# The table pass of a two-layer graph network, its VectorE work reordered by pairs and its TensorE work moved one group nearer

**Profiler page.** One profiled execution on the slowest core, in us unless ns is written; L12 is line 12 of the kernel. 1 busy time (PEld: TensorE's weight loads), 2 busy tenths in 40 slices (PEclk: granted clock), 3 DMA queues, 4 the chain that ended last, 5 costly groups with the idle time before them and its releaser, 6 DMA issues.

```text
span 1071.9 us, 13481 instructions
## 1 busy us (share of the span) xinstructions
PE 669.1 (62%) x3369; PEld 447.5 (42%) x3369; DVE 755.6 (70%) x2588; ACT 456.2 (43%) x1311; POOL 759.7 (71%) x796
## 2 busy tenths in 40 slices
PE   1355566666666666755539999989896554455430
PEld 1232334434434433433338878777773222222210
DVE  3468688788688788778988888888857555555540
ACT  1233556656656656566527566666552000000000
POOL 5777777777777777776177777777705777777775
PEclk9878877867777868778859999999999566666755
DMA  5735555455555555554324444444424344444520
GB/s 146 230 111 150 150 145 151 150 152 139 160 154 140 161 154 140 159 154 119 127 53 141 136 139 123 141 136 117 143 89 136 119 146 136 138 140 139 159 76 33
DMA packets 65044, 145.52 MB, mean 136 GB/s; under 512 B 17994, under 2 KB 19009, under 8 KB 64054
## 3 DMA queue, kind: packets, MB, share of 16 engines
q1 hardware_dynamic: 39734, 96.46, 28.0%
q0 software_dynamic: 25088, 47.56, 17.5%
q10 hardware_dynamic: 144, 0.63, 0.2%
HBM read 109.79 MB, written 64.26 MB: 162 GB/s over the span
## 4 chain that ended last, share of the span: by engine, by line
POOL 32%; DVE 30%; issue 18%; DMA 11%; PE 7%; ACT 1%; POOLq 0%; DVEq 0%; ACTq 0%
POOL out_dram L556 14%; POOL xs L488 11%; DVE xn L718 7%; POOL xd L488 7%; DMA xd<-in_x_dram,idx_dst 6%; DVE bst L664 5%; DVE run L759 3%; DMA out_dram<-aux,idx_out 3%; PE bank L972 2%; DVE hd L878 2%; DVE newton L675 2%; DMA xs<-table,idx_y 2%; DVE rstd L675 2%; DVE big L765 1%; PE bank L1067 1%
## 5 line engine op out<-in xcount | busy, mean ns | idle before, releaser
L556 POOL DMA_INDIRECT out_dram<-aux,idx_out x196 | 192.6, 983 | 91.9 <-issue 55.1
L488 POOL DMA_INDIRECT xs<-table,idx_y x196 | 186.1, 950 | 75.6 <-issue 54.3
L488 POOL DMA_INDIRECT xs<-in_x_dram,idx_src x196 | 187.1, 955 | 66.0 <-issue 59.9
L488 POOL DMA_INDIRECT xd<-in_x_dram,idx_dst x196 | 190.4, 972 | 59.7 <-issue 59.1
L972 PE MATMUL bank<-ident,xn 128*128 128x128 f32 x588 | 95.0, 305 | 152.9 <-ACT big L1198 85.8
L664 DVE BATCH_NORM_STATS2 bst<-xs 128x6 f32<-128x128 f32 x392 | 84.5, 279 | 108.7 <-DMA xd<-in_x_dram,idx_dst 107.3
L972 PEld LDWEIGHTS bank<-ident,xn 128*128 128x128 f32 x588 | 74.0, 155 | 194.4 <-issue 106.1
L1114 PE MATMUL bank<-big,wp 128*128 128x512 f32 x98 | 78.4, 894 | 100.5 <-DVE bank L944 100.1
L1028 PE MATMUL bank<-hs,wp 128*128 128x512 f32 x98 | 86.4, 979 | 77.2 <-DVE run L759 74.2
L718 DVE TENSOR_SCALAR xn<-xs,mean,rstd 128x128 f32<-128x128 f32 x392 | 110.8, 364 | 1.8
L960 DVE SCALAR_TENSOR_TENSOR aux<-bank,sm,xd 128x512 f32<-128x512 f32 x49 | 36.7, 749 | 105.8 <-DMA out_dram<-aux,idx_out 105.8
(11 more groups left out here) (140 smaller groups left out, 1357.5 us busy)
## 6 DMA issues: line engine op xcount, KB each, us to landing
out_dram<-in_x_dram SPq DMA_DIRECT2D x48, 512.0 KB
table<-xs SPq DMA_DIRECT2D x49, 256.0 KB, 2.2
table<-big SPq DMA_DIRECT2D x49, 256.0 KB, 4.4
xd<-table SPq DMA_DIRECT2D x49, 256.0 KB, 2.7
xn<-exps_dram SPq DMA_DIRECT2D x45, 256.0 KB, 3.4
aux<-in_src_dram SPq DMA_DIRECT2D x49, 200.0 KB
aux<-in_eaT_dram SPq DMA_DIRECT2D x49, 128.0 KB
xs<-in_x_dram,idx_src POOLq DMA_INDIRECT x196
```

Source lines behind the costliest of these rows:

```text
L488: pool.indirect_dma_start(tile(buf, u, j), None, source, bass.IndirectOffsetOnAxis(ap=index[:, c:c + 1], axis=0)).then_inc(done[u], 16)
L556: pool.indirect_dma_start(out, bass.IndirectOffsetOnAxis(ap=idx_out[:, c:c + 1], axis=0), tile(aux, u, j), None, bounds_check=last_row, oo ...
```

**Old kernel.**

- median of 3 runs: 1073.43 us (1072.67 to 1073.74)
- profiled execution: 1073.51 us, span 1071.9 us
- TensorE busy: 669.1 us, 62%
- VectorE busy: 755.6 us, 70%
- ScalarE busy: 456.2 us, 43%
- GpSimd busy: 759.7 us, 71%
- granted clock of TensorE, mean: 0.796 of full speed

**Reference program.**

```python
h = jnp.maximum(_layernorm(x, axis=-1), 0.0)
x = x + _L0_gnn_ref(h, ...)            # concat(xi, xj - xi) @ W + b, segment_max, relu
h = jnp.maximum(_layernorm(x, axis=-1), 0.0)
# second layer, row = src, col = dst
alpha = concat(x_proj[row], x_proj[col], edge_proj) @ W_att + b_att   # softmax over all edges
m = gelu(concat(x[row], x[col], edge_attr) @ W_m1 + b_m1)
m = gelu(m @ W_m2 + b_m2)
out = zeros.at[col].add(softmax(alpha) * (m @ W_m3 + b_m3))
x = x + out
```

**Modification.** VectorE now takes the statistics of both groups of a pair, the links, and then normalizes and spreads the first and at once the second group; the last three groups go through all four steps singly. One chain for the first layer's rows (`chain_y(LAST - 5)`) moves behind the first pair. TensorE does `first_b(n)`, `turn_g_b(n - 1)` and `second_b(n - 1)` in the round of `turn_b(n)`, where it did them for n-1 and n-2; ScalarE's order follows.

```diff
             def links_b(n):
                 for _ in norm_links(n // 2 % 2, 0, TPG):
                     pass
-                if n == 1:
-                    chain_y(LAST - 5)
...
-            for n in range(0, LAST - 1):
-                if n >= 2:
-                    applies_b(n - 2)
-                    spread_b(n - 2)
+
+            for n in range(0, LAST - 2):
                 stats_b(n)
                 if n % 2:
                     links_b(n)
-
-
-            links_b(LAST - 2)
-            applies_b(LAST - 3)
-            spread_b(LAST - 3)
-            applies_b(LAST - 2)
-            stats_b(LAST - 1)
-            links_b(LAST - 1)
-            spread_b(LAST - 2)
-            applies_b(LAST - 1)
-            stats_b(LAST)
-            links_b(LAST)
-            spread_b(LAST - 1)
-            applies_b(LAST)
-            spread_b(LAST)
+                    applies_b(n - 1)
+                    spread_b(n - 1)
+                    applies_b(n)
+                    spread_b(n)
+                if n == 1:
+                    chain_y(LAST - 5)
+            for n in range(LAST - 2, G):
+                stats_b(n)
+                links_b(n)
+                applies_b(n)
+                spread_b(n)
...
-            for n in range(0, LAST):
+            for n in range(0, G):
                 turn_b(n)
-                turn_y_b(n + 1)
-                if n >= 2:
-                    turn_g_b(n - 2)
+                if n < LAST:
+                    turn_y_b(n + 1)
                 if n >= 1:
-                    first_b(n - 1)
-                if n >= 2:
-                    second_b(n - 2)
-            turn_g_b(LAST - 2)
-            first_b(LAST - 1)
-            second_b(LAST - 2)
-            turn_b(LAST)
-            turn_g_b(LAST - 1)
-            second_b(LAST - 1)
-            first_b(LAST)
+                    turn_g_b(n - 1)
+                first_b(n)
+                if n >= 1:
+                    second_b(n - 1)
             turn_g_b(LAST)
...
-            for n in range(0, LAST):
+            for n in range(0, G):
                 relu_b(n)
-                copy_y_b(n + 1)
+                if n < LAST:
+                    copy_y_b(n + 1)
                 norm_y_b(n + 2)
-                if n >= 2:
-                    keep_g_b(n - 2)
                 if n >= 1:
-                    gelu1_b(n - 1, 0)
-                    gelu1_b(n - 1, 1)
-                if n >= 2:
-                    gelu2_b(n - 2)
...
+                    keep_g_b(n - 1)
+                gelu1_b(n, 0)
+                gelu1_b(n, 1)
+                if n >= 1:
+                    gelu2_b(n - 1)
```

**Estimate beforehand.** GpSimd's gathers were taken to bound the table pass, unchanged at about 10.05 us per pair. Only the end of the pass was to shorten, by 4 to 5 us, giving likeliest 1068.9 us, range 1066.5 to 1072.5.

**Outcome.** New time over old: 1.0076, so slower.

The changed kernel took 1080.97 us (median of 8 runs, 1079.94 to 1082.02), the kernel before 1072.82 us beside it (8 runs). The ratio is 1.0076, 95% interval 1.0065 to 1.0087: slower by about 8.2 us. The forecast was 1068.9 us.

The account below looks back on a forecast made before the run.

Parts of the forecast that it names:

- the size of the ReLU's wait: In TensorE's queue, the first product waits for its own group's ReLU: about 0.3 us per group, 9.4 us per pair.
- GpSimd keeps 10.05 us per pair: Table pass: GpSimd's gathers set the pace, so the steady part keeps about 10.05 us per pair.
- The tail is 4 to 5 us shorter: End of the table pass: last first product follows the last scan at once; logits complete near 795.4, 4 to 5 us sooner.
- The way to slower: Table pass: burst leaves TensorE two waits per pair, 0.4 us over GpSimd's pace, 24 pairs, 1079 us; chance of slower 0.11.

**Why the prediction was wrong.**

**The main cause.** The change put the first product of a group into the same round of TensorE's queue as the transposes of that group, so it waits for ScalarE's ReLU of its own group. The first product starts 1.63 us after the first transpose, and only 0.88 us of that is filled with transposes. The 0.75 us left over makes a group 5.24 us on TensorE (561.10 to 802.31 for 46 groups), where before the pass went at GpSimd's 5.02 us (562.91 to 793.84). That is 46 x 0.224 = 10.3 us. In the first ten of these groups a third set of transposes fills 0.44 us more of the wait, and a group takes the same 5.24 us: the loop through the ReLU sets the time, not TensorE's work. With the wait covered by four matmuls that do not need the ReLU, and nothing else altered, the kernel took 1067.3 us instead of 1081.0 us and the pair fell from 10.5 to 10.0 us.

**The step that failed: the size of the ReLU's wait.** The prediction named this wait but put it at 0.3 us per group, 9.4 us per pair, under GpSimd's 10.05 us. It measured 0.75 us, and with a slower first pair of matmuls (0.46 us instead of 0.39 us) 0.83 us over the 4.41 us of the old order: 10.49 us per pair. The prediction gives no working for its 0.3 us; beside 0.88 us of transposes it leaves a round trip of 1.18 us, and 1.63 us was measured. In the trace the ReLU starts 0.79 us after the first transpose, lasts 0.60 us, and the product begins 0.24 us behind it. Where both engines had been idle (690.56 to 691.25 before the change) the ReLU started after 0.69 us; the other 0.10 us is the GELU of the second product, which stands ahead of it in ScalarE's queue and which the prediction left out. Without that GELU in the way a group would still take some 5.14 us (an estimate, 5.24 less 0.10), over GpSimd's 5.02 us.

**"GpSimd keeps 10.05 us per pair."** That held only while TensorE stayed below it. The margin was 0.65 us per pair by the estimate, and two waits per pair, each mis-sized by 0.45 us or more, used it up. From 622 us on GpSimd then stood 0.4 to 1.0 us ahead of most pairs, where 0.30 us is usual. With the wait covered, it ran at 10.00 us per pair. That GpSimd alone set the pace before the change is less sure than the prediction has it: of the profile's chain of waits from 560 to 780 us, its gathers and their landing had 12%, normalizations and scans 22%; with the wait covered, gathers and landing had some 32%. VectorE with its hand-overs ran at nearly the same pace. A slip of reading beside it: the two gathers that the prediction took as starts of a pair's first group are each the second gather of the pair's second group; being eight gathers apart they still give the pair's pace.

**"The tail is 4 to 5 us shorter."** The mechanism is right. In the changed kernel VectorE's wait for the last logits fell from 9.26 to 6.17 us, but the pass reached its tail 10 us late. With the ReLU covered the wait fell to 3.55 us, and the stretch from the last gather's start to the reduction behind the logits took 16.04 us (777.24 to 793.28) instead of 21.52 us (778.63 to 800.15): 5.5 us saved. Another 1.7 us lie between the first and the last gather (243.9 instead of 245.6 us).

**The sum of the change**, from the first gather to the reduction behind the logits, is this. The third group is transposed 29.10 us behind the first gather instead of 29.88 us: -0.8 us. 46 groups at TensorE's pace: +10.3 us. From the last group's transposes to the reduction 5.13 us (802.31 to 807.44) instead of 6.31 us: -1.2 us. Together +8.3 us, as the profile must give; the medians differ by 8.2 us.

**The chance.** The way to slower that the prediction wrote down (two waits per pair, 0.4 us over GpSimd's pace, 24 pairs, about 10 us against the tail, 1079 us) came within 2 us, and its pace per pair (10.49 against 10.05 us) was right. The nearness of the total is partly luck: it put the waits down to the burst, where TensorE shows the same 5.24 us per group without one, and it set 4.5 us of tail against them, where the start and the tail together gave back 2.0 us. It had too small a chance, because the margin it rested on was an unmeasured hand-over.

**Not the burst, in this kernel.** The burst is VectorE's normalizing and spreading of both groups of a pair in a row. Its second scan waits 30.1 us in all for ScalarE's copies, the largest wait of VectorE, and the slowdown is not there: with TensorE nearer and no burst TensorE needs the same 5.24 us per group (1086.3 us), and with the burst and a covered ReLU the pair takes 10.00 us. It is not harmless everywhere: with the burst alone and TensorE in its old order the kernel took 1091.7 us, since the second scan of a burst then waits for a product that TensorE starts only behind the burst's first transposes, a loop of 10.67 us per pair. TensorE's clock has no part: in both kernels the granted clock was 1.00, the 2.4 GHz level, from 610 to 780 us.

**Open.** It is not known why the kernel with TensorE nearer and no burst ran up to 4.6 us over its profiled execution. Nor is it known how much of the 6 us that the covered kernel gains over the kernel before is the burst's: TensorE nearer with a covered ReLU and no burst was not run.

**What to carry to other kernels.**

When a product moves next to the transposes that feed it, count the whole round trip through the engine in between, from the first transpose to the first matmul that can start, and set it against the work that lies in the queue in the meantime; any rest is paid in every round once it makes that engine the slowest. A product with several terms should begin with those that need nothing fresh: here four reordered matmuls turned a loss of 8 us into a gain of 6 us. Where two engines' paces lie as near each other as here (10.05 and an estimated 9.4 us per pair), a forecast rests on the smallest hand-over, so take that from a row of the trace before the change is made.

**What the runs showed of the hardware that was not expected.**

The round trip from TensorE through ScalarE and back took 1.63 us for a ReLU of 0.60 us: 0.79 us from the first of four 128x128 transposes to the start of the ReLU, and 0.24 to 0.25 us from its end to the first matmul. TensorE's queue moves on 0.44 us after it starts four transposes when it has been busy and 0.49 us after when it has been idle, but an idle ScalarE started on their result only after 0.69 us, so the pace of a set of transposes understates the time until its result can be used by at least 0.20 us. In the kernel before the change:

```profile
690.56 0.66 PE L972 MATMUL bank<-ident,xn 128*128 128x128 f32 x4 [0.53 <-DVE xn L718]
...
691.05 0.60 PE L972 MATMUL bank<-ident,m_a 128*128 128x128 f32 x4
```

The ReLU on these transposes started at 691.25, on a ScalarE that had been idle for 0.50 us.
